# Attention of a transformer layer: scores in 32-row tiles, products with v in fp32 by 32-column tiles, denominators 128 rows at once

**Profile.** The page is one execution under the profiler, slowest core; times in us unless marked ns, Lnnn a source line. Parts: engine busy times, 40 slices in busy tenths (PEclk is TensorE's granted clock), DMA queues, the critical chain, the costliest instruction groups (busy, mean ns, idle before and its releaser), DMA issues. The chain is left out here.

```text
span 1198.8 us, 24662 instructions
## 1 busy us (share of the span) xinstructions
PE 1073.8 (90%) x8390; PEld 1020.4 (85%) x8390; DVE 800.2 (67%) x1449; ACT 670.0 (56%) x1360; POOL 496.1 (41%) x541
## 2 busy tenths in 40 slices
PE   6999999999999958788985989779999999899994
PEld 6999999999999947677764878679989989898893
DVE  6655657575665767887886653369766676666772
ACT  5655546454554626666664433267666666666661
POOL 0060000000000035566552346047777777777775
PEclk9999999999999989999997989979999999999997
DMA  7585325252532311000000024176666666666662
GB/s 257 196 265 204 129 92 173 75 194 75 208 115 97 106 47 44 2 18 1 17 19 1 0 89 158 36 275 202 202 202 202 202 202 202 202 202 203 210 193 31
DMA packets 56916, 160.22 MB, mean 134 GB/s; under 512 B 14385, under 2 KB 32434, under 8 KB 56722
## 3 DMA queue, kind: packets, MB, share of 16 engines
q1 hardware_dynamic: 43938, 137.05, 31.7%
q0 software_dynamic: 12912, 22.25, 9.2%
HBM read 136.38 MB, written 20.80 MB: 131 GB/s over the span
## 5 line engine op out<-in xcount | busy, mean ns | idle before, releaser
L1659 ACT ACTIVATE e_w_hi<-e_w_raw 128x512 fp32r<-128x512 f32 x243 | 143.2, 624 | 44.9 <-DMA e_w_raw<-in_ffn_w 44.9
L607 POOL TENSOR_SCALAR b_v_lo<-b_frame 128x4096 fp32r<-128x4096 f32 x1 | 10.9, 10904 | 352.6 <-DVE b_frame L852 352.6
L1611 POOL TENSOR_TENSOR e_w_lo<-e_w_raw,e_w_hi 128x512 fp32r<-128x512 f32 x81 | 106.0, 1309 | 84.2 <-DMA out<-e_yo,e_row 36.2
L348 DVE TENSOR_TENSOR a_w_lo<-a_w_raw,a_w_hi 128x512 fp32r<-128x512 f32 x204 | 128.4, 685 | 1.4 <-ACT a_w_hi L278 1.4
L421 PE MATMUL a_ps_g<-a_x_hi,a_w_hi 128*128 128x256 f32 x384 | 109.8, 286 | 12.5 <-DVE a_x_lo L353 9.6
L1790 PE MATMUL e_ps_o<-e_w_hi,e_h_hi 128*128 128x256 f32 x324 | 96.1, 297 | 27.1 <-DVE e_h_lo L1730 26.6
L1701 DVE TENSOR_TENSOR e_w_lo<-e_w_raw,e_w_hi 128x512 fp32r<-128x512 f32 x162 | 114.0, 744 | 4.4 <-ACT e_w_hi L1659 4.4
L288 ACT ACTIVATE a_g_act<-a_ps_g 128x512 f32<-128x512 f32 x96 | 57.3, 597 | 103.9 <-PE a_ps_u L423 103.9
L361 DVE SCALAR_TENSOR_TENSOR a_hid<-a_ps_u,a_w_col,a_g_act 128x512 f32<-128x512 f32 x96 | 72.0, 750 | 63.7 <-ACT a_g_act L288 63.7
L278 ACT ACTIVATE a_w_hi<-a_w_raw 128x512 fp32r<-128x512 f32 x204 | 112.6, 616 | 3.3 <-DMA a_w_raw<-in_cond_w 3.3
L291 ACT ACTIVATE a_h_hi<-a_hid 128x512 fp32r<-128x512 f32 x96 | 60.6, 632 | 92.0 <-PE a_ps_d L442 54.0
(11 more groups left out here) (224 smaller groups left out, 3830.6 us busy)
## 6 DMA issues: line engine op xcount, KB each, us to landing
e_w_raw<-in_ffn_w SPq DMA_DIRECT2D x81, 770.0 KB, 6.5
a_w_raw<-in_cond_w SPq DMA_DIRECT2D x68, 768.0 KB, 4.4
x_slots<-a_slots POOLq DMA_DIRECT2D x27, 258.0 KB, 5.3
e_x_raw<-x_slots SPq DMA_DIRECT2D x27, 258.0 KB, 2.7
e_b<-in_be POOLq DMA_DIRECT2D x27, 128.0 KB, 5.3
a_x_raw<-in_xT SPq DMA_DIRECT2D x8, 256.0 KB, 5.4
b_x_raw<-in_xT SPq DMA_DIRECT2D x8, 256.0 KB, 3.2
d_x_raw<-x SPq DMA_DIRECT2D x8, 256.0 KB, 2.4
```

The source lines that it names most:

```text
L348: dve.tensor_tensor(w_lo[:, slot, cols], w_raw[raw][:, cols], w_hi[:, slot, cols].bitcast(F32), ALU.subtract).then_inc(w_lo_ok, 1)
L1611: pool.tensor_tensor(w_lo[:, slot, cols], w_raw[slot][:, cols], w_hi[:, slot, cols].bitcast(F32), ALU.subtract)
L1659: act.activation(w_hi[:, slot, cols], w_raw[slot][:, cols], ACT.Copy).then_inc(w_hi_ok, 1)
```

**Old kernel.**

| | before |
|---|---|
| time, median of 3 | 1200.88 us (1197.31 to 1201.28) |
| the profiled execution: span | 1198.8 us |
| TensorE busy | 1073.8 us, 90% |
| VectorE busy | 800.2 us, 67% |
| ScalarE busy | 670.0 us, 56% |
| GpSimd busy | 496.1 us, 41% |
| last matmul of the first mixture begins | 435.2 us |
| mean granted TensorE clock | 0.969 |

**Computes.**

```python
qkv = query @ in_proj_weight.T + in_proj_bias
q, k, v = jnp.split(qkv, 3, axis=-1)
q = relu(to_heads(q)); k = relu(to_heads(k)); v = to_heads(v)
theta = (pi / 2 * arange(1, L + 1) / L)
q_ = concat([q * sin(theta), q * cos(theta)]); k_ = concat([k * sin(theta), k * cos(theta)])
kv = einsum('bshd,bshm->bhmd', k_, v)
z = 1.0 / maximum(einsum('blhd,bhd->blh', q_, k_.sum(axis=1)), EPS)
attn = einsum('blhd,bhmd,blh->blhm', q_, kv, z)
x = x + attn @ out_w.T + out_b
```

**Change tried.** Queries are written twice, once for the even and once for the odd heads, each with the channels of the other parity zeroed by the scale and bias of the Relu. A score matmul takes 32 rows (two heads) as its own tile of the array. The masked scores stay fp32; v is padded to 32 columns per head and fills a 32-column tile; ones make the denominators by matmuls of their own. The clamp, the reciprocal and the division act on 128 rows; the division is moved to GpSimd, with `late_tails`. ScalarE and VectorE of the first mixture split its result straight from PSUM. Loops over blocks are written out.

```diff
 # the first mixture
+            def batch_heads(it, half, last):
+                b = it * 2 + half
+                act.wait_ge(down_ok, it * NQ + (half + 1) * BQ + 2)
+                act.activation(of_batch(k.c_hi, b), by_group(ps_d[half]), ACT.Copy).then_inc(c_hi_ok, 1)
...
-                        dve.tensor_copy(out, ps_d[half][:, :, :]).then_inc(c_ok, 1)
+                        dve.tensor_tensor(of_batch(k.c_lo, b), by_group(ps_d[half]), of_batch(k.c_hi, b).bitcast(F32),
+                                          ALU.subtract).then_inc(c_ok, 1)
 # the attention, ScalarE
+            def queries(it):
...
+                    for o in range(2):
+                        ins = act.activation(qq[it % 2][:, e, o, :], ps_a[e][:, :], ACT.Relu, bias=bq[:, o, e:e + 1],
+                                             scale=k.head_sb[:, C_PAR + o:C_PAR + o + 1])
...
+            for i in range(4 * C):
+                act.activation(w_hi[:, weight_piece(i)], k.attn_raw[:, weight_piece(i)], ACT.Copy).then_inc(w_hi_ok, 1)
 # GpSimd
+                pool.tensor_tensor(an[n % 2][:, :, :], num[n % 2][:, :, :], rec[n % 2][:, :, :], ALU.mult
+                                   ).then_inc(an_ok, 1)
...
+                pool.tensor_tensor(at_lo[it % 2][:, :, cols], an[n % 2][:, :, :], at_hi[it % 2][:, :, cols].bitcast(F32),
+                                   ALU.subtract).then_inc(alo_ok, 1)
 # VectorE
+            def masked(n):
...
+                for j in range(NJ):
+                    dve.wait_ge(s_ok, n * NJ + j + 1)
+                    dve.tensor_tensor(sm[n % 2][j][:, :, :, :].rearrange("p e o t -> p (e o) t"),
+                                      ps_s[j][:, :, :, :].rearrange("p e o t -> p (e o) t"), mask, ALU.mult
+                                      ).then_inc(m_ok, 1)
+            def denominators(n):
+                dve.wait_ge(pv_ok, n + 1)
...
+                dve.tensor_scalar(den[n % 2][:, :, :], ps_o[n % 2][:, 1, :, :], EPS, None, ALU.max).then_inc(den_ok, 1)
+                dve.wait_ge(den_ok, n + 1)
+                dve.reciprocal(rec[n % 2][:, :, :], den[n % 2][:, :, :]).then_inc(rec_ok, 1)
...
+            for n in range(N):
+                it, g = divmod(n, NG)
+                masked(n)
+                if n >= 1:
+                    denominators(n - 1)
+                if g == 2 and it >= 1:
+                    residual(it - 1)
+                if g == 3 and it + 1 < SG:
+                    values(it + 1)
 # TensorE
+            def scores(n):
...
+                for e in range(C):
+                    for j in range(NJ):
+                        if e == 0 and n >= 1:
+                            pe.wait_ge(m_ok, (n - 1) * NJ + j + 1)
+                        rows = slice(j * ROWS, (j + 1) * ROWS)
+                        mm = pe.matmul(ps_s[j][:, e, :, :], kk[it % 2][rows, e, tok], qq[it % 2][rows, e, :, tok],
+                                       start=True, stop=True, tile_position=(j * ROWS, 0))
+                        if e == C - 1:
+                            mm.then_inc(s_ok, 1)
+            def attend(n):
+                it, g = divmod(n, NG)
+                pe.wait_ge(m_ok, (n + 1) * NJ)
...
+                for e in range(C):
+                    for o in range(2):
+                        for j in range(NJ):
+                            rows = slice(j * ROWS, (j + 1) * ROWS)
+                            pe.matmul(ps_o[n % 2][rows, 0, e, :], v_pad[it % 2][:, g, e * NJ + j, o, :],
+                                      sm[n % 2][j][:, e, o, :], start=(e == 0 and o == 0), stop=(o == 1),
+                                      skip_group_check=True, tile_position=(0, j * ROWS))
+                for o in range(2):
+                    for j in range(NJ):
+                        rows = slice(j * ROWS, (j + 1) * ROWS)
+                        mm = pe.matmul(ps_o[n % 2][rows, 1, :, :], ones[:, o, :], sm[n % 2][j][:, :, o, :], start=False,
+                                       stop=(o == 1), skip_group_check=True, tile_position=(0, j * ROWS))
+                mm.then_inc(pv_ok, 1)
...
+            for n in range(N):
+                it, g = divmod(n, NG)
+                scores(n)
+                if n >= 1:
+                    attend(n - 1)
+                if it + 1 < SG:
+                    if g == 0:
+                        queries(it + 1)
+                    if g == 1:
+                        keys(it + 1)
+                if g == 2 and it >= 1:
+                    if it == 1:
+                        pe.wait_ge(w_lo_ok, 4 * C)
+                    output(it - 1)
+                if g == 3 and it + 1 < SG:
+                    values(it + 1)
+            attend(N - 1)
+            output(SG - 1)
```

More of the change, by code:

```diff
@@ L196, in stage_cond, with of_batch, by_group @@
         block = ctx.enter_context(nc.Block())
+        def of_batch(half, b):
+            return half[:, :, :].rearrange("p c (g b s) -> p c g b s", b=B, s=GRP)[:, :, :, span(b, 1), :].rearrange("p c g o s -> p c (g o) s")
+        def by_group(ap):
+            return ap[:, :, :].rearrange("p c (g s) -> p c g s", s=GRP)
         @block.sync
@@ L310, in step @@
                         x_heads(1 - half, it * 16 + 16 * (1 + half))
+                    done = (it, half, last) if ql == BQ - 1 else None
                     if not (last and q == NQ - 1):
-                        hidden(it, q + 1)
+                        hidden(it, q + 1, done)
+                    else:
+                        batch_heads(*done)
             with act.Fori(0, STEPS - 1) as it:
@@ L487, in stage_attention @@
         sh_raw = sb("sh_raw", [P, CHUNK])
-        c_hi = sb("c_hi", [P, C, SGT], F32R)
-        c_lo = sb("c_lo", [P, C, SGT], F32R)
         x_raw = sb("x_raw", [P, C, B, SGP])
[L491 to L505, removed]
+        bq = sb("bq", [P, 2, C])
+        qq = [sb(f"qq{i}", [P, C, 2, SGT]) for i in range(2)]
+        kk = [sb(f"kk{i}", [P, C, SGT]) for i in range(2)]
+        v_pad = [sb(f"v_pad{i}", [P, NG, HP, 2, ROWS]) for i in range(2)]
+        ones = sb("ones", [P, 2, ROWS])
+        sm = [[sb(f"sm{i}_{j}", [P, C, 2, P]) for j in range(NJ)] for i in range(2)]
+        den = [sb(f"den{i}", [P, C, P]) for i in range(2)]
+        rec = [sb(f"rec{i}", [P, C, P]) for i in range(2)]
+        num = [sb(f"num{i}", [P, C, P]) for i in range(2)]
         an = [sb(f"an{i}", [P, C, P]) for i in range(2)]
-        at_hi = sb("at_hi", [P, C, SGT], F32R)
-        at_lo = sb("at_lo", [P, C, SGT], F32R)
-        o_tmp = sb("o_tmp", [P, SGT])
+        at_hi = [sb(f"at_hi{i}", [P, C, SGT], F32R) for i in range(2)]
+        at_lo = [sb(f"at_lo{i}", [P, C, SGT], F32R) for i in range(2)]
         ps_a = [ps(f"ps_a{i}", [P, SGT]) for i in range(2)]
-        ps_s = [ps(f"ps_s{i}", [P, 4 * P]) for i in range(2)]
-        ps_o = [ps(f"ps_o{i}", [VW, NJ, C, P]) for i in range(2)]
+        ps_s = [ps(f"ps_s{j}", [P, C, 2, P]) for j in range(NJ)]
+        ps_o = [ps(f"ps_o{i}", [P, 2, C, P]) for i in range(2)]
         cst_in = sem("cst_in")
@@ L522, in stage_attention @@
         late_lo_ok = sem("late_lo_ok")
-        qm_ok = [sem(f"qm{o}_ok") for o in range(2)]
         zero_ok = sem("zero_ok")
[L525 to L530, removed]
+        bq_ok = sem("bq_ok")
+        qkp_ok = sem("qkp_ok")
+        q_ok = sem("q_ok")
+        k_ok = sem("k_ok")
+        vp_ok = sem("vp_ok")
         v_ok = sem("v_ok")
-        v_hi_ok = sem("v_hi_ok")
-        v_lo_ok = sem("v_lo_ok")
         s_ok = sem("s_ok")
         m_ok = sem("m_ok")
-        sm_hi_ok = sem("sm_hi_ok")
-        sm_lo_ok = sem("sm_lo_ok")
         pv_ok = sem("pv_ok")
@@ L545, in stage_attention, with by_batch, tokens, of_group @@
         op_ok = sem("op_ok")
-        o_ok = sem("o_ok")
         x2_ok = sem("x2_ok")
         block = ctx.enter_context(nc.Block())
[L551 to L575, removed]
+        def by_batch(ap):
+            return ap.rearrange("p (g b s) -> p b g s", g=NG, b=B)
+        def tokens(half, it, c):
+            return half[:, c, it * SGT:(it + 1) * SGT]
+        def of_group(half, it, g, c):
+            return half[:, c, it * SGT + g * P:it * SGT + (g + 1) * P]
+        def weight_piece(i):
+            part, c = divmod(i, C)
+            if part < 3:
+                return slice(c * 3 * D + part * D, c * 3 * D + (part + 1) * D)
+            return slice(W_O + c * D, W_O + (c + 1) * D)
         def late_piece(i):
@@ L592, in late_of, with _ @@
             return n - 4 if PW + SW + 4 <= n < LATE + 4 else None
[L594 to L599, removed]
+        @block.sync
+        def _(sp):
+            sp.dma_start(sh_raw[:, :], k.shared_w[0]).then_inc(sh_in, 16)
+            sp.dma_start(k.cst[:, :], k.consts).then_inc(cst_in, 16)
+            x_v = k.xT.rearrange("p c (b s) -> p c b s", b=B)
+            for it in range(SG):
+                if it:
+                    sp.wait_ge(x2_ok, it * C)
+                for c in range(C):
```

(281 more changed lines are left out.)

237 lines of the change are left out of this document (42 added, 195 removed).

**Effect.** The edit saved 8.2% of the run time.

| | before | after |
|---|---|---|
| time, median | 1200.1 us | 1100.1 us |
| ratio | | 0.9183 (0.9151 to 0.9215) |
| the profiled execution: span | 1198.8 us | 1098.9 us |
| TensorE / VectorE busy | 90% / 67% | 92% / 65% |
| last matmul of the first mixture begins | 435.2 us | 434.7 us (-0.5) |

A forecast was written before the change was run, and what follows sets the result against it. The prediction saw no engine full in the attention, each step bound by a chain through TensorE, VectorE, ScalarE, GpSimd and back. It summed 1201 - 46 (loop) - 9 (ahead of the loop) to about 1146 us, range 1118 to 1192 us.

The forecast's parts named there:

- they hand over to each other, so I take 8 us a group: Attention loop: TensorE needs 5.4 us, VectorE 6.2 us a group; with handing over, 8 us instead of 10.9 us.
- the 1.2 us set aside for values and residual: VectorE in the attention loop: about 1.2 us a group as a share of each block, within its 6.2 us.
- 46 us: Attention loop: gain forecast for 16 groups, each going from 10.9 us to 8 us.
- About 9 us ahead of the loop: Before the attention loop: TensorE's 13.1 us idle for split weights shrinks by about 9 us, c coming already split.
- The account of before: Attention, 435 to about 648 us: no engine full, each step going TensorE, VectorE, ScalarE, GpSimd and back; 10.9 us a group.
- The rival: Attention: tiles take turns, TensorE needs 13.0 us a group, 34 us more less 9 us: 1226 us; slower given 0.10.
- The condition: TensorE in the attention: whether four tiles work side by side, scores and products taking 2.6 us instead of 10.2 us.

**Why the direction was right and the size too small.**

The kernel went from 1200.1 to 1100.1 us; 1146 us was forecast, with a range down to 1118 us.

**The main cause.** Before, VectorE set the pace of the attention within each of its four blocks, about 9.4 us for a group of 128 tokens, and three seams, from the last mask multiply of a block to the first of the next, took 11.1 us each. The change cut VectorE's work to about 5 us a group and let TensorE keep up by running four 32-wide tiles at once, with projections spread over the groups. A group now takes 5.9 us on average, and from the first to the last mask multiply of the 16 groups 90.2 us pass, against 174.7 us. Both halves are needed. With VectorE's query masks, 32-row clamps and division put back, the kernel took 1148.9 us, so half of the gain was gone. With as many passes over the whole array instead of tiles, the heads not kept apart, it took 1212.9 us, slower than before. No run put the projections back at the ends of the blocks, so the share of the seams (26 us by the distances, an estimate) is not shown by itself.

**The step that failed** is "they hand over to each other, so I take 8 us a group". It is the 6.2 us counted for VectorE, the busier of the two (TensorE 5.4 us), plus 1.8 us of assumed waiting. Measured are 5.9 us a group on average (15 groups from 448.8 to 537.2 us). VectorE was busy 76.4 of the 90 us from 450 to 540 us, so 5.1 us a group: masks, clamp and reciprocal take 4.5 us back to back, and the 1.2 us set aside for values and residual were about 0.6 us. TensorE needs 5.94 us in a group with a projection: scores 0.74, products and ones about 1.5, projections 2.6 us and about 1.1 us at the three changes between whole array, row tiles and column tiles, a term that the forecast lacked. In such a group TensorE does not wait: the scores of a group are issued ahead of the products of the group before, and VectorE takes the reciprocals while TensorE projects. This is read from the trace; no run changed that order. Waiting is left in the three groups with the values, which take 7.8 us, and the groups without a projection make up for it with about 4.5 us. So the loop gained 84.5 us and not 46 us. The two engines are close to balance: with a third of the projections in the loop left out the kernel took 1098.1 us, no change clear of noise, though at a lower granted clock in places; with the matmuls of each tile issued together the products took 1.4 us a group longer and the kernel 1117.3 us (one run).

**What else the sum held.** About 9 us ahead of the loop were forecast and 10.7 us came, but for another reason than the one given. It was put down to less splitting of c and of the weights ahead of the first projection, so that this term came out near was luck. In fact a GpSimd fill of 10.9 us had held up a VectorE subtraction for 9.3 us instead of 0.7 us; with such a fill put back alone the changed kernel took 1114.4 us and TensorE waited 12.5 us again. The Trainium skill (SBUF — State Buffer, Who interferes with whom) says that VectorE and GpSimd share a port pair as an exclusive lock, which an instruction with two inputs in SBUF needs while GpSimd reads there; the 9.3 us agree, though by the records the subtraction ends 1.2 us before the fill. The way from the last mask multiply to the next stage became 3.4 us shorter, which the sum left out.

**The account of before** was half right. The forecast saw no engine full and a chain over four engines. But VectorE, busy 25.3 of 30 us in a stretch that holds a seam, waited only about 22 of the 175 us of the loop and was the limit within a block; more than half of its waits lie in the seams, which a mean of 10.9 us a group hides. The chain itself counted less: with the split of the masked scores through ScalarE and GpSimd put back the changed kernel took 1128.2 us, 28 us more, and GpSimd then was busy 28.4 of 30 us.

**The rival** was well placed: tiles that take turns were put at 1226 us, and without tiles the kernel took 1212.9 us. The condition was the open question, and the tiles ran side by side: from the first score to the matmul behind the last of the ones 2.95 us pass, against 10.49 us over the whole array. The Trainium skill (TensorEngine Tiling (Array Packing), Overview) gives up to four times; the trace agrees with 3.6 times, changes of form included.

**What to carry to other kernels.**

Take an engine's pace from a stretch without seams, and count the seams by themselves: a mean over both hides that one engine was nearly full. Where two engines keep a group of work ahead of each other, the busier engine's sum was the right price (5.94 us of TensorE in a group of 5.95 us); where they need each other's results within a step, price the waits of that step (7.8 us with the values). Tiles paid here because many short contractions and narrow outputs filled TensorE, and only as far as the engine that empties PSUM was made lighter too.

**What the runs showed of the hardware that was not expected.**

- A fill of 128x4096 on GpSimd (10.6 us) held up even a VectorE multiplication of 128x2 until it ended, 10.55 us; mask multiplies with one input in PSUM kept 0.62 to 0.69 us beside a busy GpSimd.
- Issued tile by tile, score passes still took 0.76 us for 16, as in turns (0.74 us), and ones issued after all products started at 489.49 us, before the last products at 489.60 us.
- Going from whole-array matmuls to row tiles, to column tiles and back left 0.33 to 0.41 us without a weight load each; with all passes over the whole array these places had no more than 0.05 us. The Trainium skill (TensorEngine Tiling (Array Packing), Key Properties) says that a change of the tiling mode drains the engine; the gaps agree.
